# Six Toeplitz groups of each layer loaded in part, their outer bands copied on the chip

### What is the reference?

```python
x = x + _layernorm(_L0_attn_ref(_layernorm(x, axis=-1), ...), axis=-1)
x = x + _layernorm(_L0_ffn_ref(_layernorm(x, axis=-1), ...), axis=-1)

# in _L0_attn_ref, for each of NL = 4 layers (h is B=16, H=128, L=512)
z = _layernorm_channels(h, ln_w[i], ln_b[i])
kf = jnp.fft.rfft(K, n=2 * Lz)
uf = jnp.fft.rfft(z, n=2 * Lz)
y = jnp.fft.irfft(uf * kf, n=2 * Lz)[..., :Lz]
y = y + z * D_skip[:, None]
y = jax.nn.gelu(y)
out = jnp.einsum('oh,bhl->bol', W, y) + bvec[None, :, None]
z = out[:, :Hh] * jax.nn.sigmoid(out[:, Hh:])
h = z + h
```

### What was edited?

Groups 17, 19, 22, 24, 27 and 29 of each layer no longer load all of their Toeplitz matrix. One DMA loads rows 32 to 95 from column 32 on, and a second one rows 96 to 127 of the last 32 columns. Since a row is its neighbour shifted by one column, rows 0 to 31 are rows 32 to 63 moved by 32 columns: VectorE copies them. Rows 96 to 127 are copied from rows 64 to 95 by ScalarE. VectorE's copy for group g + 6 stands behind its reduction of group g. The columns that are neither loaded nor copied are zeros in every group and are left by the full load that used the slot before. ScalarE's normalisation in place of the first layer is spread between its copies. The two f16 halves of a word are stored in the other order.

```diff
+HALF_LOADED = (17, 19, 22, 24, 27, 29)
+BAND = 32
+COPY_AHEAD = 6
...
+        def copy_up(g):
+
+            t = toep_words(g)
+            return t[0:BAND, :, 2 * BAND:L], t[BAND:2 * BAND, :, BAND:L - BAND]
+
+        def copy_down(g):
+
+            t = toep_words(g)
+            return t[3 * BAND:P, :, 0:L - BAND], t[2 * BAND:3 * BAND, :, BAND:L]
...
+                if g in HALF_LOADED:
+
+                    for row, n, col in ((BAND, 2 * BAND, BAND), (3 * BAND, BAND, L - BAND)):
+                        src = bass.AP(kd, at_g + (row + col) * 2, [[2, n], [KROW * 2, GROUP], [1, 2 * (L - col)]])
+                        sp.dma_start(toep_slot(g)[row:row + n, :, col:L, :].rearrange("p g l k -> p g (l k)"),
+                                     src).then_inc(s_toep[s], 16)
+                else:
+                    src = bass.AP(kd, at_g, [[2, P], [KROW * 2, GROUP], [1, 2 * L]])
+                    sp.dma_start(toep_slot(g).rearrange("p g l k -> p g (l k)"), src).then_inc(s_toep[s], 16)
...
+                for i, g in enumerate(HALF_LOADED):
+                    act.wait_ge(s_toep[g % TOEP_SLOTS], toep_landed(layer, g))
+                    A(*copy_down(g), ACT.Copy).then_inc(s_down, 1)
+                    if i == 0:
+                        act.wait_ge(s_yb_ps, layer + 1)
+                        A(y_bias.rearrange("p j h t -> p (j h) t"), bank[4].unsqueeze(2).to_broadcast([P, J * H, 4]),
+                          ACT.Copy).then_inc(s_yb, 1)
...
+                    if first_layer:
+                        in_place(H_WITH_COPIES[i + 1])
...
+                    if g in HALF_LOADED:
+                        copied = layer * len(HALF_LOADED) + HALF_LOADED.index(g) + 1
+                        pe.wait_ge(s_up, copied)
+                        pe.wait_ge(s_down, copied)
+                    else:
+                        pe.wait_ge(s_toep[g % TOEP_SLOTS], toep_landed(layer, g))
...
-                part = [k_sb[:, g * 16:(g + 1) * 16, :, k] for k in range(2)]
+                part = [k_sb[:, g * 16:(g + 1) * 16, :, k] for k in (1, 0)]
...
                 for g in range(GROUPS):
                     reduce(g)
+                    ahead = g + COPY_AHEAD
+                    if ahead in HALF_LOADED:
+                        dve.wait_ge(s_toep[ahead % TOEP_SLOTS], toep_landed(layer, ahead))
+                        V.tensor_copy(*copy_up(ahead)).then_inc(s_up, 1)
                     if g == SUM_GROUP:
                         kernel_sum()
```

More of the change, by code:

```diff
@@ L88 @@
 PARTS_OF_H = 4
-H_AHEAD = 8
+H_WITH_COPIES = [range(0, 5), range(5, 7), range(7, 9), range(9, 11), range(11, 14), range(14, 16), range(16, 16)]
 KROW = KPAD + L
@@ L109, with toep_landed @@
 TURN = 6.283185
+def toep_landed(layer, g):
+    users = range(g % TOEP_SLOTS, GROUPS, TOEP_SLOTS)
+    loads = [2 if user in HALF_LOADED else 1 for user in users]
+    return (layer * sum(loads) + sum(loads[:g // TOEP_SLOTS + 1])) * 16
 class Steps:
@@ L435, in build @@
         s_var, s_rstd = sem("ln_var"), sem("ln_rstd")
+        s_up, s_down = sem("upper_band_copied"), sem("lower_band_copied")
         s_toep = [sem(f"toep_loaded{s}") for s in range(TOEP_SLOTS)]
@@ L469, in toep_slot, with toep_words @@
             return glu16[:, s - SLOTS] if s < SLOTS + 2 else toep_last[:, :, :].bitcast(F16).rearrange("p g (l k) -> p g l k", k=2)
+        def toep_words(g):
+            s = g % TOEP_SLOTS
+            if s < SLOTS:
+                return toep[:, s]
+            if s < SLOTS + 2:
+                return glu_work[:].rearrange("p a b n -> p (a b n)").rearrange("p (s g l) -> p s g l", s=2, g=GROUP)[:, s - SLOTS]
+            return toep_last[:, :, :]
+        def copy_up(g):
[4 more added lines that the diff above has]
+            return t[3 * BAND:P, :, 0:L - BAND], t[2 * BAND:3 * BAND, :, BAND:L]
         block = ctx.enter_context(nc.Block())
@@ L519, in load_group @@
                 first = KPAD - (P - 1)
-                src = bass.AP(kd, layer * (H * KROW * 2) + (g * GROUP * KROW + first) * 2,
-                              [[2, P], [KROW * 2, GROUP], [1, 2 * L]])
-                sp.dma_start(toep_slot(g).rearrange("p g l k -> p g (l k)"), src).then_inc(s_toep[s], 16)
+                at_g = layer * (H * KROW * 2) + (g * GROUP * KROW + first) * 2
+                if g in HALF_LOADED:
[6 more added lines that the diff above has]
+                    sp.dma_start(toep_slot(g).rearrange("p g l k -> p g (l k)"), src).then_inc(s_toep[s], 16)
             def load_kernels(layer, groups=range(GROUPS)):
@@ L859, in in_conv @@
                 A(unscale_cur[:, :], unscale[:, bass.ds(layer, 1)], ACT.Copy).then_inc(s_cur, 1)
[L861 to L868, removed]
+                first_layer = isinstance(layer, int) and layer == 0
+                if first_layer:
+                    in_place(H_WITH_COPIES[0])
+                for i, g in enumerate(HALF_LOADED):
[5 more added lines that the diff above has]
+                          ACT.Copy).then_inc(s_yb, 1)
+                        act.wait_ge(s_wo_in, (layer + 1) * 16)
+                        for half, scale in ((0, 0.5), (1, 1.0)):
+                            cols = slice(half * H, (half + 1) * H)
+                            A(wo_cur[:, cols], wo[:, cols], ACT.Copy, scale=scale).then_inc(s_wo, 1)
+                    if first_layer:
+                        in_place(H_WITH_COPIES[i + 1])
                 act.wait_ge(s_cur, (layer + 1) * 2)
@@ L888, in _ @@
             in_conv(0)
-            in_place(range(H_AHEAD, QUADS))
             with act.Fori(0, NL - 1) as layer:
@@ L1088, in convolve @@
                 for g in range(GROUPS):
-                    users = len(range(g % TOEP_SLOTS, GROUPS, TOEP_SLOTS))
-                    pe.wait_ge(s_toep[g % TOEP_SLOTS], (layer * users + g // TOEP_SLOTS + 1) * 16)
+                    if g in HALF_LOADED:
[4 more added lines that the diff above has]
+                        pe.wait_ge(s_toep[g % TOEP_SLOTS], toep_landed(layer, g))
                     pe.wait_ge(s_y, layer * GROUPS + g + 1)
```

### Where does the old version spend its time?

The page is one execution under the profiler, slowest core; times in us unless marked ns, Lnnn a source line. Parts: engine busy times, 40 slices in busy tenths (PEclk is TensorE's granted clock), DMA queues, the critical chain, the costliest instruction groups (busy, mean ns, idle before and its releaser), DMA issues. The chain is left out here.

```text
span 980.0 us, 23823 instructions
## 1 busy us (share of the span) xinstructions
PE 762.3 (78%) x8401; PEld 670.9 (68%) x8402; DVE 687.6 (70%) x1725; ACT 489.5 (50%) x1009; POOL 468.0 (48%) x672
## 2 busy tenths in 40 slices
PE   0099257698576985859848697869999999999991
PEld 0088257575575765857648575668999999999991
DVE  8977966679666796667966678895564445556687
ACT  7633586069310594105940068874244454473455
POOL 2003624246442464424644338577755555556660
PEclk9996679899797997989979799857999999999996
DMA  7806999990899907999089920012234545544122
GB/s 273 335 11 197 314 333 386 342 369 2 287 386 322 388 17 272 385 320 387 33 266 387 413 114 2 1 37 74 85 110 148 154 140 158 144 118 125 47 77 105
DMA packets 115529, 197.55 MB, mean 202 GB/s; under 512 B 17500, under 2 KB 38504, under 8 KB 114792
## 3 DMA queue, kind: packets, MB, share of 16 engines
q1 hardware_dynamic: 108776, 182.62, 52.9%
q0 software_dynamic: 6656, 13.64, 4.8%
HBM read 164.38 MB, written 31.85 MB: 200 GB/s over the span
## 5 line engine op out<-in xcount | busy, mean ns | idle before, releaser
L1098 PE MATMUL bank<-zbuf,toep 128*128 128x128 f16 (+3 forms) x3328 | 142.5, 204 | 92.7 <-DVE zbuf L1473 70.0
L1098 PEld LDWEIGHTS bank<-zbuf,toep 128*128 128x128 f16 x3328 | 138.8, 101 | 97.0 <-issue 49.8
L1244 PE MATMUL bank<-toep 128*128 128x256 f16 x1452 | 170.5, 274 | 2.1 <-DVE toep L1700 2.1
L1847 DVE TENSOR_TENSOR glu_work<-bank,glu_work 128x512 f32<-128x512 f32 x121 | 83.2, 691 | 121.1 <-ACT glu_work L988 118.8
L657 POOL TENSOR_TENSOR zbuf<-zbuf,w_cur 128x256 f32<-128x256 f32 x120 | 90.0, 752 | 139.7 <-DVE zbuf L1530 139.6
L1244 PEld LDWEIGHTS bank<-toep 128*128 (+1 forms) x1452 | 142.3, 98 | 19.6 <-issue 2.1
L988 ACT ACTIVATE glu_work<-bank 128x512 f32<-128x512 f32 x121 | 72.0, 597 | 154.6 <-PE bank L1244 154.6
L1133 PE MATMUL bank<-wo_cur,glu_work 128*128 128x256 f32 x512 | 137.6, 415 | 2.5 <-ACT glu_work L878 2.2
L1530 DVE TENSOR_REDUCE zbuf<-bank 128x256 f32<-128x512 f32 x128 | 86.8, 687 | 71.8 <-PE bank L1098 64.0
L719 POOL DMA_INDIRECT z_sorted<-toep x104 | 103.7, 997 | 53.5 <-issue 25.3
L1133 PEld LDWEIGHTS bank<-wo_cur,glu_work 128*128 128x128 f32 x512 | 98.3, 202 | 44.3 <-issue 18.0
(11 more groups left out here) (270 smaller groups left out, 1373.5 us busy)
## 6 DMA issues: line engine op xcount, KB each, us to landing
toep<-kernels_dram SPq DMA_DIRECT2D x104, 1024.0 KB, 14.0
glu_work<-kernels_dram SPq DMA_DIRECT2D x16, 1024.0 KB, 14.1
toep<-z_sorted SPq DMA_DIRECT2D x73, 128.0 KB, 2.3
y_sorted<-toep SPq DMA_DIRECT2D x73, 128.0 KB, 1.9
toep_last<-kernels_dram SPq DMA_DIRECT2D x8, 1024.0 KB, 12.6
z_sorted<-ln_tmp SPq DMA_DIRECT2D x2, 3584.0 KB, 26.3
hres<-in_x SPq DMA_DIRECT2D x1, 4096.0 KB, 13.1
toep<-in_x SPq DMA_DIRECT2D x1, 4096.0 KB, 21.9
```

What stands on the lines that cost most here:

```text
L1098: last = MM(dst[:, d * (B // 4):, :], toep_slot(g)[:, c, d * P:(d + 1) * P, k], z_conv[:, 0:QUADS - d * (B // 4), g * GROUP + c].rearrange ...
L1244: last = MM(out[:, piece % 2 * XP:(piece % 2 + 1) * XP], w1_row[:, pw, weights_at(s, piece * P, P)], xT_s[:, px * XP:(px + 1) * XP], start ...
L1847: TT(inner[:, s.at % 4, :], bank[3 + s.at % 2 * 2][:, :], gate_act[:, s.at % 2, :], ALU.mult).then_inc(s_inner, 1)
```

### How long did it take before?

| what | before |
|---|---|
| time, median of 3 runs | 976.4 us (972.43 to 976.75) |
| profiled execution: time, span | 982.17 us, 980.0 us |
| busy PE, DVE, ACT, POOL | 78%, 70%, 50%, 48% of the span |
| convolution matmuls (L1098), second layer | from 255.87 to about 311 us |
| first transpose of the quads after it | 314.22 us |
| Toeplitz loads | 128 of 1,024 KB, 12.6 to 14.1 us from issue to landing (medians) |

### What was expected?

Loads were taken to bound each convolution's second half, then VectorE. About 2 us from an earlier stage end plus 0.5 us from TensorE's clock, times four, took 10 us off 976.4: 967 us, 8 in 10 within 953 to 981.

### Faster or slower?

New time over old: 1.0089, so slower.

The kernel became 0.9% slower: 985.95 us (median of 28 runs) against 977.41 us of the kernel before (28 runs). The ratio is 1.0089, with a 95% interval of 1.0066 to 1.0113. The forecast was 967 us.

A forecast was written before the change was run, and what follows sets the result against it.

The forecast's parts named there:

- the loads set the pace of the stage's second half: Second half of each convolution: TensorE waits for a load each time, 2.70 us per group for matmuls of 1.39 us.
- a partial load would save 1.2 us, 7 us per layer: Six partly loaded groups per layer: 496 KB of 1,024 KB left, 28 us in four layers if nothing else took over.
- 64 rows would leave a part of the DMA bandwidth unused: Rival at the partial loads: they land no faster than whole ones; about 986 us, slower given 0.17 in all.
- VectorE would become the limit: Second half of each convolution: VectorE, busy 21.7 of 30 us, has 8 us to spare and gets about 8 us of copies.
- ScalarE's copies were free: Second half of each convolution: ScalarE waits for TensorE there, so its copies cost nothing.
- the work of VectorE behind the last partial load: After group 29 lands: eight reductions and twenty biases remain, 12 to 14 us, so the stage ends about 2 us earlier.
- the price of the biases: VectorE's biases in the convolution stage: taken at 0.439 us each.
- a stage 2 us shorter per layer: End of each layer's convolution stage: about 2 us earlier, not the 7 us that the loads alone would save.
- The gain of 0.5 us per layer from a higher TensorE clock: First output-projection quads: denser matmuls keep TensorE's clock up, perhaps 0.5 us a layer net.
- The outcome that the prediction named for the other side, 986 us: Rival in the convolutions: copies of 1.7 us or more, or slow half loads, cost 2 to 3 us a layer; slower 0.17.

### Why was the prediction wrong?

The main cause of the slowdown: six 1.08 us copies per layer on VectorE, which sets the end of the convolution stage once the loads are faster, and which these copies also made wait for GpSimd. (The stage runs from a layer's first convolution matmul to the first transpose of the quads, the blocks of tokens of the part behind it.) With only these copies left out, the kernel took 957.25 us instead of about 986 us, and its four stages 213.4 instead of 238.6 us. With the same copies made by ScalarE it took 962.03 us.

- That the loads set the pace of the stage's second half was right in the main. With them shortened and VectorE's copies out, the stages were 18.4 us shorter than those of the kernel before (213.4 against 231.8 us). But the prediction had each group there wait for a load, and for the group at 301.10 us the profile names a reduction of VectorE, which ended at 300.97 us: VectorE was close behind the loads already.
- That a partial load would save 1.2 us, 7 us per layer, was about right, rather low: the landings show partial loads of 1.1 to 1.5 us and full ones of 2.7 to 2.9 us, and in the second layer the last partial load landed 8.0 us earlier in the stage than before. That 64 rows would leave a part of the DMA bandwidth unused did not occur: 370 GB/s with the partial loads in the stretch, against 385 GB/s. At half of that rate a partial load would have taken about 2.6 us, by an estimate from the 2.70 us of a full one. The Trainium skill, page "SBUF — State Buffer", section "Door 1: The DMA port swizzle", has a partition's port follow from its bits 4 to 2 and bit 6; by that formula rows 32 to 95 reach all ports. The trace agrees: 1.1 to 1.5 us for 496 KB.
- That VectorE would become the limit was right (busy 4.94 and 5.00 of 5 us near the end of the stage), and its copies were put too high rather than too low: 1.08 us measured, 1.3 us estimated. ScalarE's copies were free, as forecast: no engine waits for one in the trace of the changed kernel.
- The step that failed is the work of VectorE behind the last partial load, and in it the price of the biases (VectorE's addition that follows GpSimd's multiplication in each group). The prediction had eight reductions and twenty biases left when that load lands, 12 to 14 us (its own means of 0.687 and 0.439 us give 14.3), and put nothing for GpSimd. From the landing to the end of the stage it took 19.5 us in the second layer. For 2.9 us VectorE was still at other work, a run of small operations above all, which the prediction left out; 1.1 us was the copy; the reductions and biases took 15.3 us.
- The biases took 0.540 us in the mean, 3.2 us more per layer, because VectorE and GpSimd held each other up: behind a copy of 1.08 us GpSimd's multiplication took 1.51 us, and VectorE's next bias, held up in its turn, 0.72 instead of 0.42 us. Near the end of the stage a pair of biases took 1.17 instead of 0.74 us for six groups in a row. With that multiplication left out of the changed kernel, the biases fell to 0.416 us, the work behind the last copy from 15.3 to 12.5 us, the stages from 238.6 to 225.5 us, and the kernel was 10.8 us faster beside the changed one (974.99 against 985.82 us).
- The forecast was a stage 2 us shorter per layer, the measurement 1.7 us longer (6.8 / 4). Without GpSimd's multiplication the changed kernel's stages are 1.6 us per layer shorter than those of the kernel before, and 2.1 us shorter than those of the kernel before without it (234.0 us): about what was forecast. So this term, which the prediction put at nothing, is what turned the gain into a loss. The times do not show that last comparison: without the multiplication the changed kernel took 980.73 and 974.99 us in two series and the kernel before 974.37 us.
- The Trainium skill, page "SBUF — State Buffer", section "Who interferes with whom", says that a VectorE instruction with two SBUF inputs or in a two-port mode and a GpSimd instruction that reads SBUF use one shared interface, and that the later one waits until the other is done. The trace agrees: the multiplication of 1.51 us runs for 1.03 us beside the copy (265.05 to 266.08 us) and for 0.48 us after it, a little less than the 0.61 us of a multiplication alone.
- The gain of 0.5 us per layer from a higher TensorE clock did not come. The matmuls of group 29 did keep the clock up (1.00 from 295 to 300 us, before 0.59 from 303 to 306 us) and took 1.39 instead of 2.32 us, but TensorE then stood idle for 7.38 us, where it was 3.22 us before the change. The windows of the first output projections in the second layer, first of before, then of after, show a granted clock of 0.53 and 0.50, where 0.50 is the lower of the two levels (1.2 GHz):

```profile
314.00:321.00 7.00, 6.78 (x22) 4.84 (x22) 0.00 (x0) 1.55 (x3) 0.00 (x0) 0.53 1.04 388
```

```profile
307.00:314.00 7.00, 6.75 (x20) 4.79 (x21) 0.01 (x1) 1.47 (x3) 0.00 (x0) 0.50 1.05 387
```

- The outcome that the prediction named for the other side, 986 us, has the right time by the wrong road, which is luck: it wanted copies of 1.7 us or partial loads no faster than whole ones, and neither occurred. Waiting for a landing did cost something, 1.7 us per layer at one group.

What the copies cost by their own time and what by the shared waiting can't be split into two sums that add up, since without the copies the biases got shorter by themselves (0.410 us with GpSimd still at work). How much the late copy behind the small operations costs was not tested.

### What carries over to other kernels?

Before work is given to an engine that looks 30% idle, add up what it must do in order from the point where the old limit goes away; here VectorE's idle time in the stage fell by 10.0 us in the second layer, and it was given 11.4 us of copies, waiting and longer biases. Price its other instructions at what they take when the engine is full, and look for an engine that slows it when both are at work: VectorE's copies slowed GpSimd, which slowed VectorE. The same copies on ScalarE, each 1.70 instead of 1.08 us, made the kernel 1.7% faster than before (962.03 us, ratio 0.9833), because ScalarE had been waiting there.

### What had not been expected of the hardware

The same loop of one reduction, two biases and one GpSimd multiplication ran in two lasting rhythms: 1.27 us per group with GpSimd held up (multiplications of 1.06 us, bias pairs of 0.74 us), and 1.69 us with VectorE held up (0.73 and 1.17 us). The changed kernel kept the slower one for six groups in a row, and its mean bias was 540 and 539 ns in its two traces. What chooses the rhythm was not isolated.

The part ahead of the first convolution took about 122 us in some traced executions and about 132 us in others, each with variants of both versions. The same matmuls took a mean of 232 or 233 ns where it took 122 us, and of 260 or 262 ns where it took 132 us. The kernel before itself has one trace, with the late start, and the changed kernel two, with the early one. A change of the order of 1% needs either many runs or, as here, the length of the changed stage from the trace.
